# Hyperbolic projection: part of a later batch's additions on VectorE before the results of the present one

## What was changed

On VectorE the former `update` is split into the additions (`update`, for a range of tiles) and the mean and variance (`moments`), and the former `results` into the copying of the projections (`take`) and the results proper. For each batch VectorE now does, in this order: take the projections, make the next batch's scales, add the first three mixed tiles of the next but one batch, make the results, add the other four tiles, take the moments. ScalarE takes the root of the next batch's variance ahead of the squares, and no longer behind the root of the norm.

```diff
-                def update(b):
+                def update(b, lo, hi):
                     dve.wait_ge(x_biased, b + 1)
-                    for i in range(T):
+                    for i in range(lo, hi):
                         dve.wait_ge(mixed, b * T + i + 1)
                         now = x[:, b % DEEP, i, :]
                         v.tensor_tensor(now, now, c.bank[4 + i % 4][:, 0:D], ALU.add).then_inc(x_mixed, 1)
+                def moments(b):
                     for i in range(T):
                         dve.wait_ge(x_mixed, b * T + i + 1)
                         op = v.bn_stats(stats[:, i, :], x[:, b % DEEP, i, :])
...
-                def results(b):
+                def take(b):
                     for i in range(T):
                         dve.wait_ge(projected, b * T + i + 1)
...
                     v.tensor_tensor(biased[:, :, :], said[:, :, :], ...).then_inc(biases_added, 1)
+                def results(b):
                     dve.wait_ge(ez_made, b + 1)
...
-                update(0)
+                AHEAD = 3
+                update(0, 0, T)
+                moments(0)
+                scales(0)
+                update(1, 0, T)
+                moments(1)
                 for b in range(NB):
-                    scales(b)
+                    take(b)
                     if b + 1 < NB:
-                        update(b + 1)
+                        scales(b + 1)
+                    if b + 2 < NB:
+                        update(b + 2, 0, AHEAD)
                     results(b)
+                    if b + 2 < NB:
+                        update(b + 2, AHEAD, T)
+                        moments(b + 2)
...
             @block.scalar
...
+                    if b + 1 < NB:
+                        root_variance(b + 1)
                     for i in range(T):
                         act.wait_ge(raw_made, b * T + i + 1)
                         nc.scalar.activation(act_junk[:, :], raw[:, i, :], ACT.Square, ...)
...
                     nc.scalar.activation(norm[:, :], square[:, :], ACT.Sqrt).then_inc(norm_made, 1)
-                    if b + 1 < NB:
-                        root_variance(b + 1)
```

## The program it belongs to

```python
x = x + _L0_ffn_ref(_layernorm(x)[None], ...)[0]        # its last step: out_x @ W_out + b_out
x = x + _L1_gnn_ref(_layernorm(x), edge_index, ...)

def _L1_gnn_ref(x, edge_index, W, b, mag_w, mag_b, attn_w):
    h_raw = x @ W.T + b
    h_dir = h_raw / jnp.maximum(jnp.linalg.norm(h_raw, axis=-1, keepdims=True), 1e-12)
    h_mag = jax.nn.sigmoid(x @ mag_w.T + mag_b) * 1.5
    h = h_dir * h_mag
    a_s, a_t = (attn_w[0, :F_out], attn_w[0, F_out:])
    scores = h_src @ a_s + h_tgt @ a_t                  # h_src, h_tgt: h at the ends of each edge
    ...
```

## Where the time went without the edit

| what | before |
|---|---|
| median of 3 runs | 6913.83 us (6913.38 to 6917.39) |
| the profiled execution: time, span | 6925.87 us, 6924.1 us |
| hyperbolic projection in the span | about 3085 to 3447 us |
| 3200 to 3300 us: TensorE, VectorE, ScalarE, GpSimd busy | 86.21, 55.76, 51.97, 15.96 us |
| 3200 to 3300 us: DMA engines busy, bytes moved | 61%, 192 GB/s |
| 3200 to 3300 us: granted clock of TensorE | 0.98 |

### Its profile

One profiled execution on the slowest core, in us unless ns is written; L12 is line 12 of the kernel. 1 busy time (PEld: TensorE's weight loads), 2 busy tenths in 40 slices (PEclk: granted clock), 3 DMA queues, 4 the chain that ended last, 5 costly groups with the idle time before them and its releaser, 6 DMA issues. The chain is left out here.

```text
span 6924.1 us, 103387 instructions
## 1 busy us (share of the span) xinstructions
PE 4804.1 (69%) x22307; PEld 3520.7 (51%) x22308; DVE 4378.5 (63%) x15777; ACT 2365.6 (34%) x5002; POOL 3887.9 (56%) x3787
## 2 busy tenths in 40 slices
PE   5577777777777549968746666666666643389999
PEld 5455455545555436747623343344334333278888
DVE  5576777677767668845566666666666656544444
ACT  4333333333333215524522333233233334322222
POOL 0677777777777320001177777777777735434444
PEclk8555555555555579979967777777777765599999
DMA  3322222222222352225434333443343446444444
GB/s 115 84 58 58 59 58 58 58 59 58 58 58 58 79 150 83 93 91 171 149 103 107 106 106 107 107 107 106 107 107 106 107 118 212 147 76 67 68 68 63
DMA packets 470539, 649.11 MB, mean 94 GB/s; under 512 B 116180, under 2 KB 355477, under 8 KB 470069
## 3 DMA queue, kind: packets, MB, share of 16 engines
q0 software_dynamic: 173680, 387.99, 24.3%
q1 hardware_dynamic: 296493, 257.73, 12.4%
HBM read 497.63 MB, written 147.77 MB: 93 GB/s over the span
## 5 line engine op out<-in xcount | busy, mean ns | idle before, releaser
L696 POOL DMA_INDIRECT ea_rows<-a_table,ea_src_now x1664 | 1606.8, 966 | 655.1 <-issue 470.0
L696 POOL DMA_INDIRECT eb_rows<-b_table,eb_src_now x1664 | 1601.3, 962 | 566.9 <-issue 475.0
L943 PE MATMUL bank<-ea_msg,ea_hot 128*128 128x136 f32 x3328 | 1136.0, 497 | 85.6 <-DVE ea_msg L820 83.8
L943 PE MATMUL bank<-eb_rows,eb_hot 128*128 128x257 f32 x3328 | 1068.3, 457 | 82.9 <-DVE eb_hot L824 82.0
L943 PEld LDWEIGHTS bank<-ea_msg,ea_hot 128*128 128x128 f32 x3328 | 880.9, 329 | 206.5 <-issue 103.7
L842 DVE TENSOR_TENSOR b_sums<-b_sums,bank 128x257 f32 x1664 | 704.2, 423 | 232.4 <-PE bank L943 196.7
L842 DVE TENSOR_TENSOR a_sums<-a_sums,bank 128x136 f32 x1664 | 489.6, 294 | 390.9 <-PE bank L943 346.4
L943 PEld LDWEIGHTS bank<-eb_rows,eb_hot 128*128 128x128 f32 x3328 | 584.2, 213 | 269.9 <-issue 111.1
L2204 POOL DMA_INDIRECT out<-ex_y,ex_token x212 | 350.9, 1655 | 522.5 <-DVE ex_y L2298 506.4
L824 DVE TENSOR_SCALAR eb_hot<-ramp_row,eb_place,eb_weight 128x128 f32<-128x128 f32 x1664 | 571.4, 366 | 22.7 <-ACT eb_weight L866 22.7
L853 ACT ACTIVATE eb_away<-bank,minus_ramp 128x512 f32<-128x512 f32 x416 | 286.0, 687 | 704.2 <-PE bank L890 704.2
(11 more groups left out here) (499 smaller groups left out, 8058.0 us busy)
## 6 DMA issues: line engine op xcount, KB each, us to landing
ex_xs<-routed SPq DMA_DIRECT2D x212, 129.5 KB, 2.1
ea_rows<-a_table,ea_src_now POOLq DMA_INDIRECT x1664
eb_rows<-b_table,eb_src_now POOLq DMA_INDIRECT x1664
swt<-st_swt SPq DMA_DIRECT2D x14, 1792.0 KB
hp_swt<-swt SPq DMA_DIRECT2D x14, 1792.0 KB
b_table<-hp_rows SPq DMA_DIRECT2D x14, 903.0 KB, 6.7
fr_h<-b_table SPq DMA_DIRECT2D x14, 903.0 KB
x_gp<-x SPq DMA_DIRECT2D x14, 896.0 KB, 5.2
```

The source lines that it names most:

```text
L696: nc.gpsimd.indirect_dma_start(rows[:, p, s, :], None, table, bass.IndirectOffsetOnAxis(ap=src_now[:, p, s:s + 1], axis=0)).then_inc(gathe ...
L943: nc.tensor.matmul(ring[k % Q][:, 0:width], hot[:, k // Q % 2, k % Q, :], rhs, start=True, stop=True).then_inc(summed, 1)
```

## Expected

TensorE's mid-mix wait for a freed bank was taken to bound the projection, with the load loop close behind. Twelve batches gaining 1.6 us each (19 us) plus 3.23 us in the last make 22 us: 6892 us, range 6877 to 6908.

## Timing with the edit

Change in run time: -0.29%.

The kernel after the change takes 6894.64 us (median of 8 runs, 6892.21 to 6900.75), the kernel before 6914.3 us beside it (median of 8, 6911.18 to 6920.15): a ratio of 0.9971, with a 95% interval of 0.996 to 0.9982. That is 19.7 us, 0.29%, with an interval of about 12 to 28 us.

What follows compares the result with a forecast made beforehand.

Steps and rivals of the forecast that it cites:

- What bounds the stage before: one wait for a freed bank in each mix: Hyperbolic projection, mid-mix: TensorE waits 2.26 us for VectorE to add a mixed tile and free its bank; this wait goes.
- The load stands close behind and takes part of the gain: Projection's load loop: load issued 9.5 us into the mix, usable 13.0 us later; TensorE waits about 1.2 us a batch.
- The banks come free while ScalarE squares: Projection batch: VectorE takes three mixed tiles ahead of the results, freeing banks during ScalarE's squares, so the 2.26 us wait goes.
- The load's own time grows a little, to 13.25 us, because the store of `x` comes nearer: Projection's load of x: the nearer store makes the batch 22.75 us instead of 22.5; twelve batches gain 1.6 us each.
- The 2.8 us of a batch of 24.36 in which TensorE isn't at its 21.54 us of work are mostly the wait: Projection batch of 24.36 us: TensorE works 21.54 us; the rest is mostly one 2.26 us wait in the middle of the mix.
- At the end of the stage 3.23 us go, in which ScalarE waited for the scales: Last projection batch, without a mix: the 3.23 us in which ScalarE waits for the scales goes too.
- The sum: 22 us: Whole projection: twelve batches' 19 us and the last batch's 3.23 us together gain 22 us, giving 6892 us.
- The strongest way to the other side: a load stretched to 16.5 us: Projection's load, stretched by the nearer store of x: each batch 26.0 us, the kernel 6930 us; chance of slower 0.05.

## Review

### Why the prediction was right in its time, and which of its terms were off

The main cause of the outcome: the change took TensorE's wait out of the middle of every mix, 2.2 to 3.75 us in each of twelve batches, because VectorE now adds three mixed tiles, and so frees their banks, ahead of the batch's results and not behind them. Its two halves, run apart, show it. With the three additions put back behind the results, and the scales left early, the kernel took 6912.66 us, 0.9992 of before (0.9983 to 1.0001), and the waits were back at 2.14 to 2.56 us. With the scales put back and the additions left ahead, it took 6900.01 us, 0.997 of before (0.9958 to 0.9982), near the 0.9971 of the whole change.

- *What bounds the stage before: one wait for a freed bank in each mix.* Right. In the trace of the kernel after the 56 matmuls of a mix run in one piece, 12.25 or 12.35 us.

- *The load stands close behind and takes part of the gain.* Right in the mechanism. A load goes out when the results of the batch in its buffer are made; the results now follow the third mixed tile. In the trace of after the load goes out 9.53 us into the mix (9.5 forecast) and can be used 12.8 us later. Of the 9.5 the parts, as they were named, come to 9.6 (5.3, 0.5, 3.4 and 0.4). TensorE waits 0.56 to 1.67 us for the load ahead of eleven mixes, 9.6 us in all. With four buffers in place of three this wait is gone, a batch takes 21.27 us and the kernel 6879.27 us. The prediction gave 21.54 us of work for TensorE alone and 6877 us for a kernel that it alone paces.

- *The banks come free while ScalarE squares.* Not so in the trace of after, though it cost nothing. In a batch of it the squares end 1.7 us into the mix, and the three additions start 4.07 to 5.48 us into it: the first two wait for GpSimd, which starts on the load together with the mix and takes 4.0 us. The fifth tile, the first that needs a freed bank, starts only some 7 us into the mix, so TensorE doesn't wait. But the results, and so the next load, now hang on the third addition. Another number of tiles ahead was not run.

- *The load's own time grows a little, to 13.25 us, because the store of `x` comes nearer.* This step missed. The store does come nearer (3.1 to 3.9 us behind the load's issue where it was 6.3 to 8.0), but from issue to GpSimd's start the eleven loads took 12.6 to 13.7 us, 12.9 in the mean, and 13.3 in the mean before. So a batch, which took 24.36 us before, takes 22.41 and not the forecast 22.75, which is 1.95 us less and not 1.6: over twelve batches 23.4 us and not 19.

- *The 2.8 us of a batch of 24.36 in which TensorE isn't at its 21.54 us of work are mostly the wait.* Right, but the rest had no name. Over the ten batches of that mean the wait is 2.36 us and matmuls at a lower clock cost 0.47 (21.54 + 2.36 + 0.47 = 24.37). In four of all twelve mixes before, the 24 matmuls behind the wait took 6.9 to 7.1 us instead of 5.45, at a granted clock of 0.50 at first, the level of 1.2 GHz. That is 6.4 us in the traced execution; in a second one of the same kernel it was two mixes and 3.2 us. None of the twelve mixes of the kernel after has it. The Trainium skill, "TensorE: Matmul & The Clock Gate", section "Part 1: The HAM clock gate (the "warmup" mystery)", says that throttled is the default state of this clock, with half the rate when TensorE has been idle, and that activity releases it; the rows agree in these four mixes, with 0.50 behind a wait of 2.46 us and 1.00 from 3228 us on, in the midst of the matmuls; behind the other eight waits, of 2.20 to 2.44 us, the matmuls show no drop.

- *At the end of the stage 3.23 us go, in which ScalarE waited for the scales.* Right but for the size: the last two stores of table rows moved from 20.15 to 16.45 us apart, 3.7 us.

- *The sum: 22 us.* The medians gained 19.7 us (about 12 to 28), the stage 30.6 between the two traces. The sum was made from a traced execution of before that took 6925.87 us, 11.6 us over the median; a second traced one was 7.3 us over its median, and that of after 1.1 us. Measured on the traces, the terms were too small: twelve batches at 1.95 us and 3.7 us at the end are 27.1 us. That 6892 came so near to 6894.64 us is therefore in part luck: terms that are too small for the traces met medians that gained less than the traces did. What sets these two traced executions of before over their medians stays open. The mixes at the low clock cost 6.4 us in one and 3.2 in the other, so they can explain no more than that, even if the other runs had none.

- *The strongest way to the other side: a load stretched to 16.5 us.* It did not come; the longest load of the kernel after took 13.7 us to GpSimd's start.

### What to carry to other kernels

When a wait goes, look for the next loop around the same buffers before its whole length is counted as gained: add the times from the start of the work to the release of the buffer, to the issue of the load, to its landing, and set the sum against the work (here 9.53 + 12.8 us against 21.3 us of TensorE's); the longer of the two is the new pace. If the load's loop is the longer one, one more buffer takes it away, here another 0.3%. And a wait of TensorE can cost more than its length; read the matmuls behind it too, against the same matmuls in a batch without the drop.

### What the runs showed of the hardware

The granted clock does not fall behind every wait of the same length: in one execution of the kernel before, the 24 matmuls behind one wait of 2.27 us took 5.45 us and those behind another of 2.27 us 7.03.

GpSimd's addition can hold up a small operation of VectorE. In the timeline of all engines of the kernel before:

```profile
3213.61 3.99 POOL L1620 TENSOR_TENSOR hp_x<-hp_x,hp_b_out 128x1792 f32<-128x1792 f32 x1 [20.47 <-DMA hp_swt<-swt]
...
3215.70 1.93 DVE L1661 TENSOR_TENSOR hp_biased<-hp_said,hp_att_bias 128x21 f32<-128x21 f32 x1
```

The next batch in VectorE's timeline:

```profile
3241.16 0.18 DVE L1661 TENSOR_TENSOR hp_biased<-hp_said,hp_att_bias 128x21 f32<-128x21 f32 x1
```

The addition of 21 numbers a row took 1.93 us and ended at 3217.63, with GpSimd's at 3217.60; where GpSimd had ended before it, it took 0.18 us. The Trainium skill, "SBUF — State Buffer", section "SBUF: two separate sides", says that VectorE's instructions with two inputs in SBUF and GpSimd's share a pair of ports, that whichever starts first holds it for its whole instruction, and that the other is blocked; both rows agree. In the kernel after this addition took 0.18 us in all fourteen batches; in those with a load behind them it starts just ahead of GpSimd, by 0.02 to 1.1 us. With the scales put back it came behind GpSimd's start in two batches and took 4.00 and 3.81 us. In the trace of before ScalarE waited for it twice, 0.22 and 1.51 us, and the second is the batch in which TensorE's wait is 3.75 us and not the usual 2.26: the hold is 1.7 us of the stage at most by that reading. No run took it away alone.
